# A four-layer block on one core: column sum on GpSimd, value bias as a row on the values, and a new order of loads and steps

**Profile.** How to read it: one execution, slowest core, us unless ns; L and a number is a source line. 1 busy time by engine, 2 the same in 40 slices (tenths; PEclk the granted TensorE clock), 3 DMA queues, 4 the chain that set the end, 5 groups by cost and what they waited for, 6 DMA issues and landing times.

```text
span 262.5 us, 6355 instructions
## 1 busy us (share of the span) xinstructions
PE 251.3 (96%) x2288; PEld 210.7 (80%) x2288; DVE 227.7 (87%) x416; ACT 142.3 (54%) x237; POOL 181.8 (69%) x226
## 2 busy tenths in 40 slices
PE   6989999999989999999999999999999999999993
PEld 3867888898979897887897899888788887777683
DVE  2879888777989999998799789989999899887896
ACT  4477798635274455457352658663437475266340
POOL 3185899999997929899759697466378554563371
PEclk9999999999999999999999999999999999999999
DMA  6999940502752846466048236563535525110204
GB/s 192 314 369 387 384 118 2 120 0 62 172 130 61 181 133 164 114 145 122 2 112 201 54 109 141 124 159 86 146 100 126 124 61 123 42 42 4 81 0 160
DMA packets 29110, 33.93 MB, mean 129 GB/s; under 512 B 4056, under 2 KB 20632, under 8 KB 29080
## 3 DMA queue, kind: packets, MB, share of 16 engines
q1 hardware_dynamic: 29080, 33.54, 47.3%
HBM read 25.00 MB, written 8.39 MB: 127 GB/s over the span
## 4 chain that ended last, share of the span: by engine, by line
PE 74%; DVE 8%; POOL 7%; issue 4%; ACT 3%; DMA 2%; SPq 1%; DVEq 0%; POOLq 0%; ACTq 0%
PE psum L964 12%; PE psum L966 11%; PE psum L965 11%; PE psum L1143 9%; PE psum L1128 6%; PE psum L1106 5%; PE psum L1058 4%; PE psum L1059 4%; PE psum L1130 3%; PE psum L1104 2%; PE psum L988 2%; ACT E L776 2%; PE psum L1048 2%; DMA X<-L_attn_a_x 2%; POOL X L606 2%
## 5 line engine op out<-in xcount | busy, mean ns | idle before, releaser
L633 POOL TENSOR_SCALAR_AFFINE_SELECT E<-E 128x512 f32<-128x512 f32 x64 | 40.4, 656 | 36.4 <-ACT E L776 36.2
L776 ACT ACTIVATE E<-psum 128x1536 f32<-128x1536 f32 x32 | 46.3, 1448 | 30.6 <-PE psum L1143 16.3
L913 DVE TENSOR_REDUCE nmax<-psum 128x4 f32<-128x512 f32 (+1 forms) x64 | 59.4, 944 | 1.9 <-PE psum L1106 1.8
L964 PE MATMUL psum<-XT_lo,wb_hi 128*128 128x256 f32 x128 | 37.5, 293 | 0.9 <-DVE XT_lo L839 0.9
L965 PE MATMUL psum<-XT_hi,wb_lo 128*128 128x256 f32 x128 | 36.2, 282 | 0.0
L966 PE MATMUL psum<-XT_hi,wb_hi 128*128 128x256 f32 x128 | 36.1, 282 | 0.0
L964 PE MATMUL psum<-wb_lo,XT_hi 128*128 128x256 f32 (+1 forms) x96 | 32.6, 340 | 0.1
L640 ACT ACTIVATE parts<-SH 128x512 bf16<-128x512 f32 x32 | 19.9, 626 | 21.8 <-POOL SH L626 12.6
L966 PE MATMUL psum<-wb_hi,XT_hi 128*128 128x256 f32 (+1 forms) x96 | 30.6, 319 | 0.0
L965 PE MATMUL psum<-wb_hi,XT_lo 128*128 128x256 f32 (+1 forms) x96 | 30.6, 319 | 0.0
L1106 PE MATMUL psum<-QK 128*128 128x128 bf16 x256 | 28.9, 220 | 0.2 <-DVE nmax L913 0.2
(11 more groups left out here) (119 smaller groups left out, 667.7 us busy)
## 6 DMA issues: line engine op xcount, KB each, us to landing
qk_parts<-parts SPq DMA_DIRECT2D x16, 384.0 KB, 2.8
QK<-qk_parts SPq DMA_DIRECT2D x32, 192.0 KB
QK<-qk_parts SPq DMA_DIRECT2D x32, 128.0 KB
X<-L_attn_a_x SPq DMA_DIRECT2D x8, 256.0 KB, 5.9
QK<-qk_parts SPq DMA_DIRECT2D x32, 64.0 KB
out<-X SPq DMA_DIRECT2D x6, 256.0 KB, 2.2
wb_raw<-L_attn_b_wk SPq DMA_DIRECT2D x1, 1024.0 KB, 10.1
wb_raw<-L_attn_b_wv SPq DMA_DIRECT2D x1, 1024.0 KB, 11.8
```

What stands on the lines that cost most here:

```text
L633: last = nc.gpsimd.affine_select(out=e, in_=e, compare_op=ALU.is_ge, fill=0.0, base=0, pattern=[[0, GH], [1, P]], channel_multiplier=-1)
L776: nc.scalar.activation(E[:, n % 2], bank(3, 3), ACT.Exp, scale=float(HD) ** -0.5).then_inc(done[k], 1)
L913: nc.vector.tensor_reduce(nmax[:, u % 2, g::NG, t], (bank(1, 2) if t else bank(0)).rearrange("p (h k) -> p h k", h=GH), AX, ALU.max, negat ...
L964: nc.tensor.matmul(out_, stat[0], mov[1], start=first, stop=False)
```

**Starting point.**

- time, median of 3 runs (lowest to highest): 263.52 us (263.45 to 263.81)
- the profiled execution's own time: 264.26 us
- its span in the trace: 262.5 us
- TensorE busy: 251.3 us, 96%
- VectorE busy: 227.7 us, 87%
- GpSimd busy: 181.8 us, 69%
- ScalarE busy: 142.3 us, 54%
- HBM read, written: 25.00 MB, 8.39 MB
- share of TensorE in the chain that ended last: 74%

**Task.**

```python
x = x + attn_a(layernorm(x), Wqkv, bqkv, Wo, bo)       # one head of 128, softmax over 256 keys
x = x + ffn(layernorm(x), qweight, scale, zero, bias)  # 512x512 weight from int4 pairs
x = x + attn_b(layernorm(x), wq, wk, wv, wo)           # 32 heads of 16, rotary, causal
x = x + ffn(layernorm(x), qweight, scale, zero, bias)

def attn_a(x, Wqkv, bqkv, Wo, bo):
    q, k, v = split(x @ Wqkv + bqkv)                   # 128 columns each
    return softmax(q @ k.T / sqrt(128)) @ v @ Wo + bo
def ffn(x, qweight, scale, zero, bias):
    return x @ ((nibbles(qweight) - zero) * scale).T + bias
```

**Patch.** The column sum of Wqkv is added up over its four slices on GpSimd in float32 (CW), and one float32 matmul with ones sums over the partitions. The value bias is loaded as a row spread over the partitions and added to the values of each tile on GpSimd (VB); BC, BM and BO are gone. The raw Wqkv has memory of its own below the raw third-layer weights, so the first of those (m == 0) waits for QL and CW. The pool of PSUM banks begins one turn later. The list of steps is a new one throughout.

```diff
-            nc.gpsimd.memset(TR[:, 0:P], 1.0).then_inc(ln_consts, 1)
+            nc.gpsimd.memset(ones[:], 1.0).then_inc(ln_consts, 1)
...
-            nc.gpsimd.tensor_tensor(ones[:], TR[:, 0:P], TR[:, 0:P], ALU.mult).then_inc(ones_ready, 1)
...
+                elif k == "CW":
+                    kt = st[1]
+                    pool.wait_ge(loaded["wqkv", kt], 16)
+                    if kt == 1:
+                        pool.wait_ge(loaded["wqkv", 0], 16)
+                    else:
+                        pool.wait_ge(done["CW"], kt - 1)
+                    nc.gpsimd.tensor_tensor(col_sum, wqkv_raw[:, 0] if kt == 1 else col_sum, wqkv_raw[:, kt], ALU.add
+                                            ).then_inc(done[k], 1)
+                elif k == "VB":
+                    b, t = st[1:]
+                    pool.wait_ge(loaded["bqkv",], 32)
+                    pool.wait_ge(done["QE"], upto("QE", b, t))
+                    v = qkv(b, t)[:, 2 * DA:3 * DA]
+                    nc.gpsimd.tensor_tensor(v, v, bias_v, ALU.add).then_inc(done[k], 1)
...
                 elif k == "CS":
-                    pe.wait_ge(ones_ready, 1)
-                    pe.wait_ge(done["QL"], KT)
-                    ps = take(st)[:, 0:3 * DA]
-                    for kt in range(KT):
-                        nc.tensor.matmul(ps, ones[:], wqkv_lo[:, kt], start=kt == 0, stop=False)
-                        last = nc.tensor.matmul(ps, ones[:], wqkv_hi[:, kt], start=False, stop=kt == KT - 1)
-                    last.then_inc(done[k], 1)
-                elif k == "BM":
-                    pe.wait_ge(loaded["wo1",], 16)
-                    pe.wait_ge(done["BC"], 1)
-                    nc.tensor.matmul(take(st), bias_v, wo1[:], start=True, stop=True).then_inc(done[k], 1)
+                    pe.wait_ge(done["CW"], KT - 1)
+                    nc.tensor.matmul(take(st)[:, 0:3 * DA], ones[:], col_sum, start=True, stop=True).then_inc(done[k], 1)
...
                     pe.wait_ge(done["EC"], upto("EC", st[1]))
+                    pe.wait_ge(done["VB"], last_of(("VB", st[1], 0), ("VB", st[1], 1)))
```

The start of the list, before and after:

```diff
-    ("D", "wqkv", 0), ("QH", 0), ("QL", 0), ("D", "xt", 0, 0), ("KP", 6), ("XH", 0, 0), ("XL", 0, 0), ("QA", 0, 1, 0),
-    ("QA", 0, 0, 0), ("D", "wqkv", 1), ("D", "xt", 0, 1), ("QH", 1), ("QL", 1), ("XH", 0, 1), ("XL", 0, 1),
-    ("D", "xt", 1, 0), ("QA", 0, 0, 1), ("QA", 0, 1, 1), ("XH", 1, 0), ("D", "wqkv", 2), ("XL", 1, 0), ("QH", 2),
-    ("QL", 2), ("QA", 1, 1, 0), ("D", "wqkv", 3), ("D", "xt", 0, 2), ("QH", 3), ("QL", 3), ("XH", 0, 2), ("XL", 0, 2),
-    ("D", "xt", 0, 3), ("QA", 0, 0, 2), ("QA", 0, 1, 2), ("CS",), ("XH", 0, 3), ("D", "x", 0, 1), ("XL", 0, 3),
-    ("QA", 0, 0, 3), ("QA", 0, 1, 3), ("LN", 1, 0, 1), ("D", "x", 0, 0), ("LN", 1, 0, 0), ("RS", 1, 0),
-    ("D", "x", 1, 1), ("D", "bqkv"), ("BC",), ("D", "x", 1, 0), ("CE",), ("Z", 0, 0), ("LN", 1, 1, 1), ("Z", 0, 1),
-    ("LN", 1, 1, 0), ("D", "wo1"), ("QE", 0, 0), ("BM",), ("QE", 0, 1), ("QS",), ("RS", 1, 1), ("D", "xt", 1, 1),
-    ("QT", 0), ("D", "bias_o"), ("BO",), ("BA", 1, 0, 0), ("XH", 1, 1), ("QC", 0), ("Z", 1, 1), ("BA", 1, 1, 1),
...
+    ("D", "x", 1, 1), ("D", "x", 1, 0), ("D", "wqkv", 0), ("KP", 6), ("D", "xt", 0, 0), ("D", "q"), ("D", "ww", 1),
+    ("QH", 0), ("D", "wqkv", 1), ("LN", 1, 1, 0), ("XH", 0, 0), ("D", "xt", 0, 1), ("D", "xt", 1, 0), ("QL", 0),
+    ("D", "bias_o"), ("XL", 0, 0), ("QH", 1), ("CW", 1), ("LN", 1, 1, 1), ("D", "wqkv", 2), ("QA", 0, 1, 0),
+    ("XH", 0, 1), ("D", "wqkv", 3), ("QA", 0, 0, 0), ("XL", 0, 1), ("D", "xt", 0, 2), ("XH", 1, 0), ("QL", 1),
+    ("D", "xt", 2, 0), ("QH", 2), ("CW", 2), ("D", "xt", 0, 3), ("QA", 0, 0, 1), ("XL", 1, 0), ("D", "x", 0, 1),
+    ("QA", 0, 1, 1), ("XH", 0, 2), ("RS", 1, 1), ("D", "x", 3, 1), ("D", "x", 0, 0), ("XL", 0, 2), ("QA", 1, 1, 0),
+    ("XH", 0, 3), ("QL", 2), ("D", "xt", 1, 1), ("XL", 0, 3), ("D", "xt", 2, 1), ("CW", 3), ("LN", 1, 0, 1),
+    ("QA", 0, 0, 2), ("WH", 1, 0), ("D", "x", 2, 0), ("D", "bias_f"), ("LN", 1, 0, 0), ("QH", 3), ("CS",),
+    ("D", "table"), ("WH", 1, 1), ("QL", 3), ("D", "x", 2, 1), ("QA", 0, 1, 2), ("RS", 1, 0), ("DQ",), ("D", "wo1"),
+    ("QA", 0, 0, 3), ("XH", 1, 1), ("D", "bqkv"), ("QA", 0, 1, 3), ("CE",), ("D", "ww", 2), ("QA", 1, 0, 0),
+    ("Z", 0, 0), ("D", "x", 3, 0), ("Z", 0, 1), ("D", "zs"), ("XH", 2, 1), ("QE", 0, 0), ("WT", 1), ("WT", 0),
+    ("Z", 1, 1), ("D", "xt", 3, 0), ("QE", 0, 1), ("WC", 1), ("D", "xt", 3, 1), ("XL", 1, 1), ("QT", 0),
```

More of the change, by code:

```diff
@@ L92 @@
 PLAN = [
[139 rows of a table removed]
[140 rows of a table added]
 ]
-READ_BY = {"WT": "WC", "T": "TL", "CS": "CE", "BM": "BO", "QA": "QE", "QT": "QC", "SA": "AE", "ET": "EC", "OA": "OC", "WA": "WD",
+READ_BY = {"WT": "WC", "T": "TL", "CS": "CE", "QA": "QE", "QT": "QC", "SA": "AE", "ET": "EC", "OA": "OC", "WA": "WD",
            "F": "FD", "PJ": "RO", "VP": "VV", "MT": "M2", "PV": "NA", "WO": "OD"}
@@ L249, in bank_turns @@
 def bank_turns():
-    bank_of, before, owner, pool, turn = {}, {}, [None] * BANKS, range(BANKS), BANKS - 1
+    bank_of, before, owner, pool, turn = {}, {}, [None] * BANKS, range(BANKS), BANKS
     last_s = max(i for i, st in enumerate(PLAN) if st[0] == "S")
@@ L328, in hybrid_block_kernel @@
         wqkv_hi = sb("wqkv_hi", [P, KT, 3 * DA], F32R, early)
-        low = ExitStack()
-        wqkv_raw = sb("wqkv_raw", [P, KT, 3 * DA], F32, low)
-        low.close()
         wqkv_lo = sb("wqkv_lo", [P, KT, 3 * DA], F32R, early)
@@ L345, in hybrid_block_kernel @@
         row_sum = sb("row_sum", [P, 2, B, NT], F32)
+        low = ExitStack()
+        wqkv_raw = sb("wqkv_raw", [P, KT, 3 * DA], F32, low)
+        low.close()
         wb_hi = sb("wb_hi", [P, 4, KT, C], F32R)
@@ L367, in hybrid_block_kernel @@
         qkT = sb("qkT", [P, 2, 2, S], F32)
-        ones = sb("ones", [P, P], F32R)
+        ones = sb("ones", [P, P], F32)
         EA = sb("EA", [P, NT, S], F32)
@@ L388, in hybrid_block_kernel @@
         loaded = {st[1:]: sem("loaded_" + "_".join(map(str, st[1:]))) for st in PLAN if st[0] == "D"}
-        consts_ready, consts_cleared, v_ones, ln_consts, ones_ready = (
-            sem(n) for n in ("consts", "cleared", "v_ones", "ln_consts", "ones"))
+        consts_ready, consts_cleared, v_ones, ln_consts = (sem(n) for n in ("consts", "cleared", "v_ones", "ln_consts"))
         parts_stored = [sem(f"parts_stored{i}") for i in range(2)]
@@ L479, in _ @@
                                      ).then_inc(here, 16)
+                        sp.dma_start(bias_v, bqkv[2 * DA:3 * DA].partition_broadcast(P)).then_inc(here, 16)
                     elif what == "bias_o":
@@ L598, in _ @@
                     if s == 1:
-                        pool.wait_ge(done["BO"], 1)
+                        pool.wait_ge(loaded["bias_o",], 16)
                     else:
@@ L651, in _ @@
                     copy(XT_hi[:, xt_of[st], tiles(*st[1:])], raw(*st[1:])).then_inc(done[k], 1)
-                elif k == "BC":
-                    act.wait_ge(loaded["bqkv",], 16)
-                    act.wait_ge(ones_ready, 1)
-                    nc.scalar.activation(bias_v, ones[:].bitcast(F32), ACT.Identity, scale=bqkv_c[:, 2:3]
-                                         ).then_inc(done[k], 1)
                 elif k == "CE":
@@ L670, in _ @@
                     act.wait_ge(loaded["ww", m], 16)
+                    if m == 0:
+                        act.wait_ge(done["QL"], KT)
+                        act.wait_ge(done["CW"], KT - 1)
                     copy(wb_hi[:, m, part], wb_raw[:, m, part]).then_inc(done[k], 1)
@@ L703, in _ @@
                     b = st[1]
-                    act.wait_ge(loaded["bqkv",], 16)
+                    act.wait_ge(loaded["bqkv",], 32)
                     act.wait_ge(done["QS"], 1)
@@ L807, in _ @@
                                             ALU.subtract).then_inc(done[k], 1)
-                elif k == "BO":
-                    dve.wait_ge(loaded["bias_o",], 16)
-                    dve.wait_ge(done["BM"], 1)
-                    nc.vector.tensor_tensor(bias_o[:], bank(bank_of["BM",]), bias_o[:], ALU.add).then_inc(done[k], 1)
                 elif k == "QE":
@@ L818, in _ @@
                 elif k == "QS":
-                    dve.wait_ge(loaded["bqkv",], 16)
+                    dve.wait_ge(loaded["bqkv",], 32)
                     nc.vector.tensor_scalar(bqkv_c[:, 3:4], bqkv_c[:, 0:1], float(DA) ** -0.5, None, ALU.mult
@@ L927, in _ @@
                         dve.wait_ge(done["QE"], B * NT)
+                        dve.wait_ge(done["VB"], B * NT)
                     link(nc.vector.transpose(TR[:], bank(bank_of["PV", u, 0])))
```

**Estimate beforehand.** The prediction took TensorE to bound the kernel, busy 251.3 of 262.5 us. It summed 263.5 + 4 for the head's delay, less about 1 for work removed from TensorE, to 266.3 us, range 261.5 to 269.5.

**Effect.** New time over old: 1.063, so slower.

The changed kernel takes 281.45 us (median of 4 runs, 278.16 to 283.12) against 263.66 us: 17.8 us slower by the medians. The ratio, 1.063 (95% interval 1.054 to 1.072), is of the means without the longest run of the changed kernel, which was in a slower state (283.12 us at a granted clock of 0.97 against 0.99 in the others); by it the kernel is 16.7 us slower. The execution in the trace is the shortest of the four, 278.16 us with a span of 276.4 us, so the traces show 13.9 of the 17.8 us (276.4 less 262.5), and what made the other three longer is not in any trace.

What follows compares the result with a forecast made beforehand.

Steps and rivals of the forecast that it cites:

- Direction and place: Whole kernel: slower, chance 0.66, decided by the order of arrival of loads in the head.
- the pauses of the head: Head: second Wqkv slice lands near 10 us, TensorE has only slice 0's QA pieces until about 10.8, some 3 us idle.
- The first transposes of q and k: Head: end near 22.3 us instead of 15.95, behind late X of batch 0 tile 0 and the whole dequantization.
- a delay of 6.4: Head, first q and k transposes: TensorE does about 2 us of later work meanwhile, so 4 us of delay stay.
- The sign of the arithmetic: TensorE: column sum and bias product removed, 1 to 1.6 us saved; about 1 taken off, partly beside pauses.
- these 3 us of bias adds: GpSimd, nearly full from 30 to 60 us, gets 3 us more of bias adds.
- The way to the other side: Early weights and a better middle order remove short stalls hidden in busy matmuls, ending at 261 us; faster had chance 0.28.

**Why the prediction was wrong.**

**Main cause.** The new head is what made the kernel slower: with the new arithmetic, and the new order of loads and steps up to the third layer's first projection only, the kernel took 278.27 us, 14.0 of the 17.8 us. Of these the new arithmetic in the old order is 5.7 us (269.97), and the new order of loads and steps in the head 8.3. The remaining 3.8 us, for the new order of the later steps, is a difference of medians within the scatter of the runs. (Each run is taken against the kernel before on the same chip.)

**Direction and place were right.** The forecast was slower, by the order of arrival in the head, and the trace of the changed kernel shows it. The size was wrong, in the steps below.

**The step that failed first: the pauses of the head were counted as one of some 3 us, and part of it was taken to come back.** There were two. TensorE waited 3.5 us for the first transposed x, which stands behind two X tiles of batch 1 that none of its first matmuls needs, and began with the first slice of Wqkv at 8.16 us instead of 4.84; for this the prediction had nothing. Then it waited 3.7 us for the second slice, behind qweight and wk. That this pause was near the forecast 3 us is in part luck: it was to end at about 10.8 us and ended at 14.18, since the work before it was itself late and slow. By 30 us TensorE had been idle 7.1 us more than before.

The first transposes of q and k were forecast to end near 22.3 us and ended at 25.6, since X of batch 0 tile 0 landed at 18.3 and not 16.5, and since the statistics' small operations on GpSimd took 3.7 us beside the dequantization on VectorE instead of 1.65. The prediction then kept 4 us of a delay of 6.4, on the ground that TensorE does other work meanwhile. With the arithmetic alone these transposes ended at 17.4 us; the new order put them 8.2 us later and cost 8.3. None of it is seen to come back.

**A term that was missing: the pace of TensorE behind a pause.** Its matmuls behind both pauses started 0.32 us apart instead of 0.18. TensorE's busy time rose by 1.6 us although about 1 us of work had been taken out (250.3 us with the new arithmetic in the old order, 251.3 before), so the slow pace cost an estimated 2.6 us (252.9 less 250.3). The Trainium skill, "TensorE: Matmul & The Clock Gate", section "Wait — 56ns, not 53.3ns?", states that matmuls start their columns over 1.2 GHz apart while the array is cold; 384 columns make an estimate of 0.320 us by that, and the trace agrees with its 0.32.

**The sign of the arithmetic was wrong.** The prediction took 1 us off for the column sum and the bias product removed from TensorE. Alone, the arithmetic made the kernel 5.7 us slower. With the column sum alone moved the kernel took 1.8 us more: beside GpSimd's additions VectorE's low-part subtractions took 1.07 to 1.50 us instead of 0.56 to 0.69, and TensorE waits for exactly those. In that run two of them stand in front of VectorE's first statistics of batch 0 and add 1.6 us, and these statistics began 1.7 us later (11.58 us instead of 9.84). The bias rows came with the other 3.9: eight operations of about 0.5 us on GpSimd between 16 and 51 us. From 20 to 60 us GpSimd had already been busy 34.75 of 40 us, and TensorE lost 2.05 us of work there. The trace has two ways for it, the statistics that queue behind the additions on GpSimd and a dequantization step that took 1.76 us instead of 0.68 beside GpSimd's shifted work; their shares were not measured. The prediction had named these 3 us of bias adds and given them no price.

**The new order of the later steps was given no price.** Behind the new head its cost is not settled: 3.8 us by the medians and 0.3 by the spans of the traces (276.4 against 276.1 us), and 1.5 us with qweight and wk moved back (278.45 against 276.93 us). Behind the old head (278.70 us against 269.97 with the old later order) it costs 8.7, with a wait of 3.0 us that comes from joining the two lists and is in no other run's list of longest waits. The part that every run with the new later order repeats is a wait of TensorE for VectorE before two groups of matmuls with the third layer's values, 2.1 and 1.4 us, 3.6 in all in the changed kernel, and none before. Its longer half is this pair in the trace of the changed kernel (start, duration, what):

```profile
133.18 2.89 DVE L879 SCALAR_TENSOR_TENSOR X<-shift_r,row_sum,X 128x512 f32<-128x512 f32 x1
...
133.12 2.39 POOL L626 TENSOR_TENSOR wb_lo<-wb_raw,wb_hi 128x1024 fp32r<-128x1024 f32 x1
...
139.48 1.08 PE L1145 MATMUL psum<-E,V 128*32 128x256 f32 x8 [2.14 <-DVE X L894]
```

The new order lets the two start within 0.06 us of each other. VectorE's operation, 0.74 us as a rule, ends at 136.07, 0.56 us after GpSimd's; with the 2.1 us it lost, the feed-forward's addition came late, and TensorE waited 2.14 us for the bank. The Trainium skill, "SBUF — State Buffer", section "Who interferes with whom", states that a VectorE instruction with two SBUF inputs contends with a GpSimd instruction that reads SBUF, and that the one that starts first holds the shared ports to its end; the trace agrees here (2.89 us against 0.74, ending just after GpSimd's 2.39).

**The way to the other side** (a better order of the middle removes hidden stalls, 261 us) did not happen: TensorE's idle time from 60 us on rose by 4.9 us.

**What stays open.** How the head's 8.3 us divides. With qweight and wk moved behind everything the first attention of three batches reads, the kernel took 278.45 us with the new later order and 276.93 with the old, by the medians 4.3 us less than the changed kernel and 2.0 less than the new head with the old later order, both within the scatter; the dequantization then came so late that TensorE waited 3.1 and 3.2 us for it. With the two moved only behind batch 0 it took 285.28 us, 3.2 us more than the changed kernel. The two X tiles of batch 1 in front of everything were never moved: with qweight and wk out of the way TensorE still began at 7.25 us instead of 4.84, so they may stand behind a good part of the 8.3 us. Nor was it tried whether the later order gains anything without the one overlap above.

**What to carry to other kernels.**

Here X of batch 0, issued at 10.66 us behind the large loads, landed 7.6 us later, where it had taken 4.8: behind a full load queue the order of issue decides when each engine can start. Before a megabyte is moved forward, write down the next tensor behind it and which in-order engine will stand still for it. Work taken off the bounding engine can cost more than it saves when it goes to an engine that feeds it; count what the feeder loses while both run. A list of steps planned as a whole holds its time only with its own arrivals and durations, so measure arithmetic, loads and order one by one before they are joined.

**What the runs showed of the hardware that was not expected.**

- VectorE and GpSimd slow each other in both directions: beside GpSimd's additions VectorE's subtraction of 384 columns took 1.07 and 1.36 us against 0.56 and one of 512 columns 1.50 us against 0.69, one scale-and-add 2.89 us against 0.74; GpSimd's small power operation took 1.68 us against 0.74 beside VectorE's integer operations and the cast.
- TensorE's matmuls of 384 columns started 0.32 us apart instead of 0.18 right after idle times of 3.5 and 3.7 us. The column of the granted clock read 1.00 in that stretch of the changed kernel, and 0.50 (the lower level, 1.2 GHz) where the new head ran with the old order of the later steps, at the same 0.32 us: for a stretch of a few us the distance between matmuls tells more than that column.
- With the loads in the new order the column of the queue shows 330 to 381 GB/s from 5 to 15 us where TensorE is busy 3.1 us of 10: a full queue says nothing of whether the right tensor is in it.
